# 256 embedding rows fetched one by one by SyncE in place of two GpSimd gathers

### Which function is being tuned?

```python
x = num                                            # [512, 256]
for w, b in bot:                                   # 256 -> 512 -> 256 -> 128
    x = _leaky(x @ w + b)
emb = jax.vmap(lambda t, i: t[i], in_axes=(0, 1))(tables, cat)          # [26, 512, 64]
sp = jnp.einsum('fbe,fep->fbp', emb, proj_w) + proj_b[:, None, :]       # [26, 512, 128]
feats = jnp.concatenate([x[None], sp], axis=0).transpose(1, 0, 2)       # [512, 27, 128]
dots = jnp.einsum('bne,bme->bnm', feats, feats)
inter = dots[:, _TRIU[0], _TRIU[1]]
out = jnp.concatenate([inter, num], axis=1)
for w, b in top[:-1]:                              # 607 -> 512 -> 256
    out = _leaky(out @ w + b)
out = jax.nn.sigmoid(out @ w + b)                  # 256 -> 1
```

### What was edited?

The two half pairs 8 and 9 of the second half of the samples are no longer gathered by POOL. SyncE loads, for each of the 64 samples, four row numbers from `index` into registers and issues four DMAs of one row (256 bytes) each: 256 DMAs, on one semaphore. They stand in three parts (20, 22 and 22 samples), each ahead of SyncE's wait for the dots of tile 0, 1 and 2. The order of the last steps changes too: the half pairs 8 and 9 come first among the second half, ahead of 5, 6 and 7.

```diff
     SPLIT = 5
+    BY_ROW = 4
+    ROW_PARTS = [(0, 20), (20, 42), (42, 64)]
     WHOLE = PAIRS - SPLIT
     STEPS = [(t, j, None) for t in range(TILES) for j in range(PAIRS if t < TILES - 1 else WHOLE)]
-    STEPS += [(TILES - 1, j, h) for h in range(2) for j in range(WHOLE, PAIRS)]
+    STEPS += [(TILES - 1, j, 0) for j in range(WHOLE, PAIRS)]
+    STEPS += [(TILES - 1, j, 1) for j in (*range(PAIRS - BY_ROW // 2, PAIRS), *range(WHOLE, PAIRS - BY_ROW // 2))]
...
             sp.dma_start(wp_odd[:], even_odd[1][:, WHOLE:PAIRS, :]).then_inc(odd_loaded, 16)
 
+            def fetch_rows(first, stop):
+
+                for i in range(first, stop):
+                    sample = QUADS * (i // (QUADS // 2)) + QUADS // 2 + i % (QUADS // 2)
+                    regs = [sp.alloc_register(f"row{i}_{f}") for f in range(BY_ROW)]
+                    sp.load(regs, index[sample:sample + 1, TILES - 1, NF - BY_ROW:NF])
+                    for f in range(BY_ROW):
+                        which = sp.snap(regs[f], min_val=0, max_val=NF * VOCAB - 1)
+                        at = P // 2 * (f % 2) + i
+                        sp.dma_start(emb_split[at:at + 1, 2 * SPLIT - BY_ROW // 2 + f // 2, :],
+                                     table_rows[bass.DynSlice(which, 1), :]).then_inc(rows_by_sp, 16)
+                        sp.free_register(regs[f])
+
+            sp.wait_ge(index_ready, 2)
             for t in range(TILES):
+                if t < len(ROW_PARTS):
+                    fetch_rows(*ROW_PARTS[t])
 
                 sp.wait_ge(dots_by_dve, 2 * GROUPS * (t + 1))
...
                     u = SPLIT * half + i
-                    if u == 0:
+                    if u >= 2 * SPLIT - BY_ROW // 2:
+                        continue
+                    if half == 0 and j == WHOLE:
                         pool.wait_ge(split_ready, 2)
...
                     u = SPLIT * half + j - WHOLE
-                    pe.wait_ge(gathered_split[u], 16)
+                    if u >= 2 * SPLIT - BY_ROW // 2:
+                        pe.wait_ge(rows_by_sp, 16 * BY_ROW * P // 2)
+                    else:
+                        pe.wait_ge(gathered_split[u], 16)
                     rows_k, src = EMB, emb_split[:, u, :]
```

More of the change, by code:

```diff
@@ L222, in recommender_kernel @@
         split_ready = sem("split_ready")
+        rows_by_sp = sem("rows_by_sp")
         num_loaded = sem("num_loaded")
```

### Where does the old version spend its time?

How to read it: one execution, slowest core, us unless ns; L and a number is a source line. 1 busy time by engine, 2 the same in 40 slices (tenths; PEclk the granted TensorE clock), 3 DMA queues, 4 the chain that set the end, 5 groups by cost and what they waited for, 6 DMA issues and landing times.

```text
span 156.2 us, 3910 instructions
## 1 busy us (share of the span) xinstructions
PE 117.6 (75%) x1578; PEld 90.2 (58%) x1578; DVE 58.9 (38%) x137; ACT 39.2 (25%) x117; POOL 101.7 (65%) x112
## 2 busy tenths in 40 slices
PE   0569979868988655988378649779554989999683
PEld 0433345435557545977267539777443878778671
DVE  1382354232326452144235511265441134464031
ACT  3001332223253331013233401113530121153012
POOL 5677777777777777777777777777777777500000
PEclk9999999999999996599975855999995599996999
DMA  4997645453593244323323343333345312100400
GB/s 113 277 211 136 173 68 76 52 53 39 42 204 29 32 42 81 25 27 31 30 23 32 29 82 32 27 31 26 32 37 83 26 25 33 27 7 4 63 2 5
DMA packets 11546, 9.23 MB, mean 59 GB/s; under 512 B 3263, under 2 KB 9000, under 8 KB 11528
## 3 DMA queue, kind: packets, MB, share of 16 engines
q0 software_dynamic: 3328, 3.41, 24.7%
q1 hardware_dynamic: 7399, 4.51, 13.7%
q10 hardware_dynamic: 800, 1.05, 2.2%
HBM read 7.98 MB, written 0.00 MB: 51 GB/s over the span
## 4 chain that ended last, share of the span: by engine, by line
POOL 32%; DMA 25%; PE 24%; issue 12%; DVE 2%; ACT 1%; SPq 1%; POOLq 1%
POOL emb L348 29%; DMA emb<-in_L_rec_tables_dram,index 19%; PE ps_h L627 8%; PE ps_h L667 4%; PE ps_h L680 3%; PE ps_t L594 3%; POOL emb_split L357 3%; DMA rows<-in_L_rec_top_w_dram 3%; DMA emb_split<-in_L_rec_tables_dram,index_split 2%; PE ps_g L646 2%; PE ps_p L611 2%; PE ps_p L606 2%; DMA inter<-dots 1%; SPq L286 1%; POOLq L156 1%
## 5 line engine op out<-in xcount | busy, mean ns | idle before, releaser
L348 POOL DMA_INDIRECT emb<-in_L_rec_tables_dram,index x94 | 90.0, 957 | 30.0 <-issue 24.4
L503 DVE TENSOR_TENSOR feats<-ps_p,cols 128x256 f32<-128x256 f32 (+1 forms) x57 | 27.0, 474 | 55.1 <-PE ps_p L606 51.0
L606 PE MATMUL ps_p<-embT,wp 128*128 128x128 f32 x188 | 34.0, 312 | 0.1
L594 PE MATMUL ps_t<-ident,emb 128*128 128x128 f32 x47 | 16.2, 344 | 23.6 <-DMA emb<-in_L_rec_tables_dram,index 20.5
L606 PEld LDWEIGHTS ps_p<-embT,wp 128*128 128x128 f32 x188 | 29.6, 224 | 3.1 <-issue 2.6
L390 ACT COPY embT<-ps_t 128x128 f32<-128x128 f32 (+1 forms) x57 | 15.0, 264 | 52.5 <-PE ps_t L594 52.0
L594 PEld LDWEIGHTS ps_t<-ident,emb 128*128 128x128 f32 x47 | 7.2, 154 | 31.2 <-DMA emb<-in_L_rec_tables_dram,index 24.6
L667 PE MATMUL ps_h<-inter,wt 128*128 128x128 f32 (+1 forms) x128 | 20.2, 315 | 1.2 <-DMA inter<-dots 1.2
L667 PEld LDWEIGHTS ps_h<-inter,wt 128*128 128x128 f32 (+1 forms) x128 | 18.9, 228 | 1.7 <-DMA inter<-dots 1.5
L646 PE MATMUL ps_g<-feats 128*32 128x27 f32 x1024 | 14.0, 203 | 2.1 <-issue 1.7
L516 DVE COPY dots<-ps_g 32x216 f32<-32x216 f32 x32 | 11.9, 372 | 8.7 <-PE ps_g L646 8.1
(11 more groups left out here) (41 smaller groups left out, 63.7 us busy)
## 6 DMA issues: line engine op xcount, KB each, us to landing
emb<-in_L_rec_tables_dram,index POOLq DMA_INDIRECT x94, 3.4
wp<-in_L_rec_proj_w_dram SPq DMA_DIRECT2D x2, 416.0 KB, 6.2
num<-in_r_num_dram ACTq DMA_DIRECT2D x1, 512.0 KB, 4.1
wb<-in_L_rec_bot_w_dram ACTq DMA_DIRECT2D x1, 512.0 KB, 5.4
wb<-in_L_rec_bot_w_dram SPq DMA_DIRECT2D x1, 512.0 KB, 7.8
wt0n<-in_L_rec_top_w_dram SPq DMA_DIRECT2D x1, 512.0 KB, 4.8
wt<-in_L_rec_top_w_dram SPq DMA_DIRECT2D x1, 512.0 KB, 5.3
inter<-dots SPq DMA_DIRECT2D x8, 64.0 KB, 2.7
```

The costliest lines, as they stand in the source:

```text
L348: nc.gpsimd.indirect_dma_start(emb[:, f, :], None, table_rows, bass.IndirectOffsetOnAxis(ap=index[:, t, f:f + 1].bitcast(u32), axis=0),).t ...
L503: nc.vector.tensor_tensor(by_sample(t)[:, :, qs, 2 * j + 1:2 * j + 3], ps_p[k % 2][:, :, 0:QUAD * count].rearrange("p f (g q) -> p g q f", ...
L594: nc.tensor.transpose(ps_t[0:rows_k, :], src, ident[:]).then_inc(emb_transposed, 1)
L606: last = nc.tensor.matmul(ps_p[k % 2][:, f, :], wp[:, 2 * j + f, :], embT[:, k % 2, :], start=True, stop=True)
```

### How fast was the old version?

| what | value |
|---|---|
| time, median of 3 runs | 158.92 us (158.14 to 161.0) |
| the profiled execution: time / span | 157.96 us / 156.2 us |
| granted TensorE clock, mean | 0.902 |
| busy: PE / PEld / POOL / DVE / ACT | 117.6 / 90.2 / 101.7 / 58.9 / 39.2 us |
| one gather on POOL, mean (L348, L357) | 957 ns, 943 ns |
| relay `inter<-dots`, 64 KB, from issue to landing | 2.7 us |
| chain that ended last, by engine | POOL 32%, DMA 25%, PE 24%, issue 12% |

### What happened to the run time?

Change in run time: +50.6%.

The kernel with the change took 238.62 us (median of four runs; 237.29 to 242.42), against 158.53 us for the kernel before, over its three runs and one more: 1.506 times as long, 95% interval 1.492 to 1.519. The ratio leaves out one slow run of each kernel (242.42 and 161.0 us). The profiled execution took 238.67 us; its span is 236.9 us, where it was 156.2 us.

What follows compares the result with a forecast made beforehand. POOL's gathers pace the kernel up to half pair 5, then TensorE and its copies. SyncE's 83 us of rows delay tile 2's relay, making top0 10 us late; less 2 us, that adds 8: 167 us, range 157.5 to 196.

Steps and rivals of the forecast that it cites:

- That the two gathers taken off POOL free hardly more than 0.34 us: End of POOL's work: dropping two gathers saves little beyond the 0.34 us wait at the transpose at 133.37 us.
- That the cost lies on SyncE, ahead of the relays, and that the third relay's delay sets the end: SyncE's queue: row DMAs precede the relays; tile 2's relay starts at 129, not 115.35, making its top0 10 us late.
- That the delays of the first two could be made up in TensorE's idle time: Relays 0 and 1: their delays can be made up in TensorE's idle time before the gathers; the last one's can't.
- That a sample costs 1.3 us: SyncE's row fetching: estimated 1.3 us a sample, 83 us in all; row DMAs 0.25 to 0.34 us each, loads unpriced.
- dear loads as a way past 190 us: SyncE's register loads: if they cost a microsecond each, the time goes far up, past 190 us.
- The arithmetic from there on: Tile 2's relay: 42.6 + 83 + 3.4 = 129, landing near 132; top0 10 us late, 2 given back, 8 us more.
- the 2.7 us of landing: Tile 2's relay: lands 2.7 us after its start, near 132 us, where the first top0 reading it ran at 121.68.
- The 2 us to be given back: TensorE after the late top0: 2 us returned from the 10 us delay, for gather waits that vanish.
- That there is no slowdown if a sample costs at most 1.1 us: SyncE, loads hidden: relay 2 starts by 117, before top0 asks; time 158.5 us. Within 2% had chance 0.26.

### Why was the prediction right about the direction and wrong about the size?

The main cause: SyncE needs 2.34 us for each of the 64 samples, about 150 us in all, and its row DMAs stand in order ahead of the DMAs (the relays) that carry the dots to `top0`. The relay of tile 2 started at 198.90 us instead of 115.35, TensorE stood still for 30.8, 29.8 and 33.8 us in front of the first `top0` of three tiles, and the time went from 158.5 to 238.6 us. With SyncE's part put beside the old kernel, all gathers kept and the rows read by nobody, the time was 237.5 us; with the gathers removed and the rows replaced by four block DMAs it was 158.9.

- *That the two gathers taken off POOL free hardly more than 0.34 us* was right. With only this done, the time was 0.998 times the kernel before (0.993 to 1.004). The wait of 0.34 us went, and the end stayed bound by TensorE and the copies it waits for.
- *That the cost lies on SyncE, ahead of the relays, and that the third relay's delay sets the end* was right. SyncE waited for no other engine between 42.3 and 198.9 us, so TensorE's stalls for the first two relays did not move the third. That the delays of the first two could be made up in TensorE's idle time held only in small part: of 94.4 us of stalls in all, 13.9 us came back as gather waits that vanished.
- *That a sample costs 1.3 us* is the step that failed: it took 2.34 us. The estimate priced the DMA issues, 4 x 0.25 to 0.34 us, from DMAs with constant addresses, and left next to nothing for the rest. The issues were priced well: with constant addresses a row took 0.293 us, 1.18 us a sample. The rest doubles it: register handling raises a row to about 0.42 us (1.69 us a sample, measured with all the register arithmetic and only three loads), and the load of four row numbers from SBUF, during which SyncE issues nothing, brings it to 2.34. The prediction named dear loads as a way past 190 us, but at a microsecond each; a load took 0.57 us, and the register handling, which it did not name, cost nearly as much again (1.69 - 1.18 = 0.51 us a sample).
- *The arithmetic from there on* held but for two small terms. With 2.34 us, 42.6 + 64 x 2.34 + 3.4 = 196 us for the start of the third relay, measured 198.9. The difference is the two relays between: the prediction put their ten issues at 0.34 us each, 3.4 us, from the weight pieces, and they took 3.3 us each; an issue of a relay lasts 0.62 us in the median, as it did in the kernel before. From 198.9, the 2.7 us of landing, 34.5 - 2 us of work behind it and the 2.7 us between the old span and the old median, as the prediction had them, give 237 us. The 2 us to be given back did not come: from the third late `top0` to the end it took 35.6 us instead of 34.5. Up to the transpose of the last half pair 1.1 us did come back (16.6 us instead of 17.7); behind it 19.0 us went by instead of 16.8, with a granted TensorE clock of 0.73 instead of 0.90.
- *That there is no slowdown if a sample costs at most 1.1 us* was not tried at that value. At 1.18 us, with constant addresses, the time was 163.4 us, with stalls of 6.6, 4.4 and 5.0 us at `top0`.

The delay is not only one of order. With the relays issued by ScalarE, so that nothing waited behind the rows, the time was still 225.6 us: the last row came at 194 us, and TensorE stood 60.6 us for it.

The Trainium skill, in DMA: Bandwidth & Descriptors, section Issuing engine by pattern, gives indirect transfers to GpSimd. This case agrees: 128 rows cost POOL 1.25 us (0.94 and a gap of 0.30), and SyncE 32 samples x 2.34 = 75 us.

The same page of the Trainium skill, section Issuing engines are not separate DMA queues, says that the sequencer time to start a DMA is usually small relative to the DMA itself. For rows of 256 bytes it wasn't here: SyncE spent 0.59 us a row with its share of the load (2.34 / 4), issues one after the other, while in the run with ScalarE's relays the last row landed 1.16 us after its issue began, so that two or so were under way at a time.

### What carries over to other kernels?

Price a queue that issues DMAs as an engine with a program of its own: count its instructions (loads into registers, register arithmetic, issues, gaps), multiply by their traced durations, and look for what stands behind them in program order. Before the change SyncE was free for about 66 us ahead of the third relay (13.9, 29.1 and 23.3 us in front of the three relays), by estimate room for some 110 rows at 0.59 us; it was given 256. And 128 rows in one indirect DMA cost POOL less than one sample's four rows cost SyncE. Before taking work off an engine that leads the chain, look at its last instructions: POOL and DMA made up 57% of the chain here, but nothing at the end waited for POOL's last two gathers.

### What did the runs show of the hardware?

- A DMA of one 256-byte row, 0.225 us to issue in the median with its address in registers, is no dearer by itself than one with a constant address (0.25 us in the median); the price lies in the instructions around it. The change's instructions by line (ns least/median/most):

```profile
L323 SPq TENSOR_LOAD <-index x64: 476/566/753, 42.3 to 196.5; - x64
```

```profile
L325 SPq FUSED_REGOPS  x256: 44/44/64, 43.1 to 198.4; - x128
```

```profile
L327 SPq MOVE emb_split<-in_L_rec_tables_dram x256: 29/29/43, 43.2 to 198.5; - x128
L327 SPq DMA_DIRECT2D emb_split<-in_L_rec_tables_dram x256: 224/225/309, 43.3 to 198.6; - x128
```

- Some gaps in SyncE's stream are longer, about 0.35 us instead of 0.04, at 62.45, 85.32, 110.93, 133.86, 159.19 and 182.08 us in the chain, 2 us in all. They stand 128 SyncE instructions apart, about ten samples, and 1.0 to 1.35 us after each of them begins the trace has a transfer of 8 KB of the kind "instruction" on queue q14. With constant addresses there are two such gaps, also 128 SyncE instructions apart and each followed by such a transfer. So they go with the fetching of SyncE's own program, as far as this pattern tells; no run tests it.
- After 60 us without a matmul, in the run with ScalarE's relays, TensorE's granted clock was 0.50, the lower of its two levels (1.2 GHz), for the next 10 us of nearly full work. That fits the 4.4 us by which the end took longer there than in the change (29.4 against 25.0 us), so a late input cost a little more than its wait.
